# The lo parts of the transposed rows: made by TensorE in PSUM and copied by ScalarE

## The chip, the core and the metric

The kernel runs on one core of one Trainium2 chip. The metric is device microseconds for one launch. The kernel before took 539.26 us, the median of three runs (536.47 to 539.44).

## What is computed

4096 tokens go through a small language tower of width 256, in fp32. `h` is an embedding made from the bits of the token's number by three sine layers. Two blocks follow:

```python
h = h + attn(layernorm(h))     # a gated scan over the sequence, then a swiglu of width 768
h = h + ffn(layernorm(h))      # 256 -> 1024 -> 256, with a quantized piecewise-linear gelu
# attn: x = x + scan(sigmoid(g) * tanh(v), 0.001 + 0.998 * sigmoid(d))
#       x = x + (silu(xn @ W_gate.T) * (xn @ W_up.T)) @ W_out.T,  xn = rmsnorm(x)
# ffn:  quantize(pwl_gelu(quantize(x @ w1 + b1)) @ w2 + b2), in steps of 1/256
```

The ffn rounds to steps of 1/256, so its input is needed to nearly fp32 accuracy. TensorE's one-pass type, fp32r, keeps fewer bits. The kernel therefore splits an fp32 operand into a hi part in fp32r and a lo part, the remainder, and makes a product of three: hi by hi, hi by lo, lo by hi.

## The kernel before, in words

Rows are processed in 8 chunks of 512 tokens. Everything is laid out by hand: each engine runs its own list, and the lists meet at semaphores. Body i works on three chunks at once: the first part (embedding, first norm, scan, second norm) of chunk i, the gate, up and swiglu products and the first half of the ffn of chunk i-1, and the last half of the ffn of chunk i-2. Bodies 0, 1, 8 and 9 lack some of it; 2 to 7 are a loop body. On the engines, a body has this order:

- **PE**: embedding; six pairs of gate and up products with swiglu outputs between them (`gate_up`, `swiglu_out`); the products of the scan's inputs (`folded_product`); two quarters of the ffn's second product for chunk i-2 (`down` 0 and 1); transposes of the third norm of chunk i-1 into two PSUM banks (`to_columns`, t4); `down` 2; transposes of the scan's result (t2); eight f1 products of the ffn, b = 0 to 7, with `down` 3 behind b = 1; and, ahead of the last f1 product, the transposes of the second norm of chunk i (t3) into the same two banks.
- **ACT**: tanh of the gate and the hi parts of swiglu in the gate part; then `hi_parts` of t4 (two copies of 128x512, PSUM to fp32r), and for each f1 product the conversion to an int16 number (num 0 to 7, L795). Between them stand the squares of the second norm (L799), `segments` (L683) and `grid_values` (two gelus, L691 and L692; a pair of b is one q), and `hi_parts` of t3 behind num 5. The gelus of q = 1 end the body's list; q = 2 and 3 follow in the next gate part.
- **DVE**: in the gate part the multiplications of swiglu (L980, L984) and its lo parts (L971); then the scan and the norms; `lo_parts` of t4; the quantized sums of `down` (`final`); x2 from t2 (L1048); the second norm (L1059); `interpolate` of q = 0; `lo_parts` of t3; `slopes` of q = 1 (L896, L898, L901). A lo part is PSUM minus hi, one subtraction of 128x512 each (L890).
- **POOL** has small things of the norms. **SP** issues all loads in the beginning, the down weights (w2) last but one, and the stores.

Gate and up products of chunk i wait for both hi and lo of t3, the f1 products for both of t4. Both pairs of transposes use the banks `trb`, so the next user of a bank waits until lo has been read.

The staging places of the weights share one arena of SBUF with the buffers of the loop; before, w2 had a staging place under `num`, and `seg`, the int16 segment numbers, had three buffers.

## Time and profile before

| | |
|---|---|
| median of three runs | 539.26 us |
| the profiled execution | 539.21 us |
| its span, first to last instruction | 537.4 us |
| PE busy | 475.5 us |
| DVE busy | 428.9 us |
| ACT busy | 305.1 us |
| POOL busy | 127.1 us |
| mean granted clock of TensorE | 0.966 |

The span is what the views of the trace cover; the rest of the profiled time lies around it. Busy times are sums over the whole span, and an engine that is busy most of it need not be the one that others wait for at a given place. A timeline lists the instructions of an engine in order of time; the bracket behind one gives the idle time ahead of it and the engine and line that ended it. The chain of waits is followed back from the last instruction, so a stretch of it names the engine that set the pace there.

### The profile page before, as it was taken

The numbers are of one execution on the slowest core, as the hardware profiler recorded it, in microseconds if no ns is written. First come the engines' busy times: TensorE is split into PE (matmuls) and PEld (weight loads), VectorE is DVE, ScalarE is ACT, GpSimd is POOL, SyncE is SP. The second block draws the span as 40 slices with busy tenths as digits, with TensorE's granted clock in tenths as the row PEclk, the third lists the DMA queues.
The fourth block names the chain that finished last, engine by engine and source line by source line (L and its number), as shares of the span: only waits on it lengthen the run. The fifth ranks groups of instructions, "written<-read, shape, count | busy, mean of one in ns | idle before, by whom it ended". The sixth has DMA issues, their size and how long they took to land.

```text
span 537.4 us, 7555 instructions
## 1 busy us (share of the span) xinstructions
PE 475.5 (88%) x2548; PEld 394.2 (73%) x2548; DVE 428.9 (80%) x696; ACT 305.1 (57%) x484; POOL 127.1 (24%) x150
## 2 busy tenths in 40 slices
PE   7857898988899979989899889987999989998973
PEld 4335686777788769878788779876987878777863
DVE  5756768489977899689968997799968996897596
ACT  3876334695238824784458634892378435951390
POOL 1041542206032152206211512224220621100000
PEclk9985999999899999999999999999999989998987
DMA  8500000000001000100000000100010000000101
GB/s 264 177 1 1 0 1 0 2 0 2 1 1 39 2 0 2 40 0 0 0 20 19 0 0 0 39 0 0 0 39 0 0 0 17 22 1 1 40 0 39
DMA packets 7856, 10.35 MB, mean 19 GB/s; under 512 B 733, under 2 KB 6942, under 8 KB 7838
## 3 DMA queue, kind: packets, MB, share of 16 engines
q1 hardware_dynamic: 7838, 10.12, 5.8%
q8 instruction: 10, 0.16, 0.1%
q14 instruction: 8, 0.07, 0.0%
HBM read 5.93 MB, written 4.19 MB: 19 GB/s over the span
## 4 chain that ended last, share of the span: by engine, by line
PE 43%; DVE 33%; ACT 11%; issue 10%; POOL 1%; DMA 1%; ACTq 0%; DVEq 0%; POOLq 0%; SPq 0%
PE bank L497 15%; PE bank L528 8%; PE bank L517 6%; PE bank L484 6%; DVE arena L980 5%; DVE arena L898 5%; DVE sw_lo L971 4%; DVE arena L984 3%; DVE arena L907 3%; PE bank L490 3%; ACT arena L692 2%; DVE arena L901 2%; DVE st L931 2%; PE bank L444 2%; PE bank L628 2%
## 5 line engine op out<-in xcount | busy, mean ns | idle before, releaser
L517 PE MATMUL bank<-wout_hi,sw_hi 128*128 128x256 f32 x192 | 58.3, 304 | 27.8 <-ACT sw_hi L756 17.0
L497 PE MATMUL bank<-xt_a_hi,wgu_hi 128*128 128x512 f32 x192 | 76.4, 398 | 4.0 <-DVE xt_a_lo L890 1.6
L497 PE MATMUL bank<-xt_a_hi,wgu_lo 128*128 128x512 f32 x192 | 75.1, 391 | 0.0
L497 PE MATMUL bank<-xt_a_lo,wgu_hi 128*128 128x512 f32 x192 | 74.7, 389 | 0.0
L749 ACT ACTIVATE arena<-bank 128x512 f32<-128x512 f32 x48 | 28.6, 595 | 69.4 <-DVE sw_lo L971 57.3
L517 PEld LDWEIGHTS bank<-wout_hi,sw_hi 128*128 128x128 f32 x192 | 38.4, 200 | 34.8 <-ACT sw_hi L756 18.2
L898 DVE TENSOR_TENSOR arena<-arena 128x1024 f32<-128x1024 f32 x32 | 44.0, 1375 | 22.3 <-ACT arena L692 22.3
L795 ACT ACTIVATE arena<-bank,vecs 128x512 int16<-128x512 f32 x64 | 42.7, 680 | 32.9 <-PE bank L497 32.9
L517 PE MATMUL bank<-wout_lo,sw_hi 128*128 128x256 f32 x192 | 56.1, 292 | 0.0
L517 PE MATMUL bank<-wout_hi,sw_lo 128*128 128x256 f32 x192 | 56.1, 292 | 0.0
L528 PE MATMUL bank<-wf_hi,ffn 128*128 128x256 f32 x224 | 54.1, 282 | 0.0
L528 PE MATMUL bank<-wf_lo,ffn 128*128 128x256 f32 x224 | 53.5, 279 | 0.0
L497 PE MATMUL bank<-xt_b_hi,wf_hi 128*128 128x512 f32 x128 | 52.5, 410 | 0.7
L497 PE MATMUL bank<-xt_b_hi,wf_lo 128*128 128x512 f32 x128 | 50.6, 395 | 0.0
L497 PE MATMUL bank<-xt_b_lo,wf_hi 128*128 128x512 f32 x128 | 50.6, 395 | 0.0
L780 ACT ACTIVATE arena<-bank,vecs 128x512 f32<-128x512 f32 x48 | 32.8, 688 | 26.5 <-PE bank L484 26.4
L497 PEld LDWEIGHTS bank<-xt_a_hi,wgu_hi 128*128 128x128 f32 x192 | 36.2, 188 | 12.2 <-ACT arena L795 2.0
L756 ACT ACTIVATE sw_hi<-arena 128x512 fp32r<-128x512 f32 x48 | 30.0, 624 | 24.4 <-DVE arena L984 24.4
L528 PEld LDWEIGHTS bank<-wf_lo,ffn 128*128 128x128 f32 x224 | 42.1, 188 | 0.5
L528 PEld LDWEIGHTS bank<-wf_hi,ffn 128*128 128x128 f32 x224 | 42.0, 188 | 0.5
L497 PEld LDWEIGHTS bank<-xt_a_lo,wgu_hi 128*128 128x128 f32 x192 | 36.1, 188 | 7.8
L497 PEld LDWEIGHTS bank<-xt_a_hi,wgu_lo 128*128 128x128 f32 x192 | 36.2, 188 | 6.5
(125 smaller groups left out, 1133.7 us busy)
## 6 DMA issues: line engine op xcount, KB each, us to landing
out<-arena SPq DMA_DIRECT2D x7, 512.0 KB, 3.0
arena<-f_w SPq DMA_DIRECT2D x2, 1024.0 KB, 12.9
arena<-w_gu SPq DMA_DIRECT2D x1, 1536.0 KB, 8.2
arena<-w_gvd SPq DMA_DIRECT2D x1, 768.0 KB, 4.9
arena<-w_out SPq DMA_DIRECT2D x1, 768.0 KB, 9.9
out<-arena SPq DMA_DIRECT2D x2, 256.0 KB, 2.2
arena<-ids SPq DMA_DIRECT2D x2, 128.0 KB, 3.5
arena<-w_sine SPq DMA_DIRECT2D x1, 192.0 KB, 3.7
```

The source lines that it names most:

```text
L484: mm = pe.matmul(dst, lhs, rhs, start=n == 0, stop=n == len(terms) - 1)
L490: mm = pe.transpose(trb[k][:, t * P:(t + 1) * P], src[:, t, k * P:(k + 1) * P], ident[:])
L497: mm = pe.matmul(dst, lhs, rhs, start=n == 0, stop=n == len(terms) - 1)
L517: mm = pe.matmul(dst, lhs[:, a, rows_], rhs[:, f, :], start=f == 0 and n == 0 and t % 2 == 0, stop=f == FS - 1 and n == 2 and t % 2 == 1, ...
L528: mm = pe.matmul(mmb[use % 4][:, t % 2 * D:(t % 2 + 1) * D], ffn[:, b, t * P:(t + 1) * P], wf2[e][:, b, :], start=b == 0 and e == 0, stop= ...
L749: nc.scalar.activation(th[:, f % 2], mmb[(GU0 + 2 * f) % 4][:], ACT.Tanh, scale=0.5).then_inc(th_rdy[0], 1)
L756: nc.scalar.activation(sw_hi[:, (f - 1) % RA], th[:, (f - 1) % 2], ACT.Copy).then_inc(sw_hi_rdy[0], 1)
L780: nc.scalar.activation(gvd[:, g, k], mmb[(GVD0 + n) % 4][:], ACT.Tanh, bias=gvd_b[:, g, k:k + 1], scale=1.0 if g == 1 else 0.5).then_inc(g ...
L795: nc.scalar.activation(num[:, b], src, ACT.Identity, bias=f1_b[:, b:b + 1]).then_inc(num_rdy[0], 1)
L898: V.tensor_tensor(g[:, 1], g[:, 1], g[:, 0], ALU.subtract).then_inc(diff_rdy[0], 1)
L971: V.tensor_tensor(sw_lo[:, f % RA], th[:, f % 2], sw_hi[:, f % RA].bitcast(F32), ALU.subtract).then_inc(sw_lo_rdy[0], 1)
L980: V.scalar_tensor_tensor(out=th[:, f % 2], in0=th[:, f % 2], scalar=1.0, in1=gate, op0=ALU.add, op1=ALU.mult).then_inc(sg_rdy[0], 1)
```

## The change

The lo parts of the transposed rows are no longer subtractions on DVE. After ACT has copied the hi part, PE adds minus the identity times hi to what lies in the bank (`subtract_hi`, two matmuls of 128x512 without a start), which leaves lo there, and ACT copies it (`lo_parts`, now in its list). For this the transposes of a bank start an accumulation once, at the first block, and two more semaphores are needed (`r3_mm`, `r4_mm`). Minus the identity is made once at the beginning. On PE, `down` 3 moves from behind f1 product 1 to behind the subtraction of t4. On ACT, `lo_parts` of t4 stands behind `hi_parts` of t4, that of t3 behind num 7 and ahead of the gelus of q = 1. The new matrix takes space: `seg` has two buffers, and w2 is staged where h3 lies, so its load waits until the sines are done, and the first writing of h3 waits until w2 is split.

```diff
-RM = 3
+RM = 2
...
-        st_w2 = arena[:, 16896:18944]
+        st_w2 = place["h3"]
...
+                if name == "w2":
+                    sp.wait_ge(s_tok_y, 3 * NPAIR)
...
             def to_columns(src, done):
                 for k in range(KD):
                     for t in range(NT):
-                        mm = pe.transpose(trb[k][:, t * P:(t + 1) * P], src[:, t, k * P:(k + 1) * P], ident[:])
+                        mm = pe.matmul(trb[k][:, t * P:(t + 1) * P], src[:, t, k * P:(k + 1) * P], ident[:], start=t == 0,
+                                       stop=t == NT - 1, is_transpose=True, skip_group_check=True)
                     mm.then_inc(done[0], 1)
+
+            def subtract_hi(c, hi, hi_done, done):
+
+                for k in range(KD):
+                    wait(pe, hi_done, c, k + 1)
+                    pe.matmul(trb[k][:], minus[:], hi[0][:, k], start=False, stop=True,
+                              skip_group_check=True).then_inc(done[0], 1)
...
-                if first == NCH:
+                if active(first, 2) and first < NCH:
+                    down(i, first, 2)
+                if active(first, 1):
+                    if first == 1:
+                        pe.wait_ge(s_minus, 1)
+                    subtract_hi(i - 1, xtb, t4_hi, r4_mm)
+                if active(first, 2) and first <= NCH:
                     down(i, first, 3)
-                elif active(first, 2) and first < NCH:
-                    down(i, first, 2)
                 if first == 1:
                     keep_warm(rowb[1], WARM[3], sines3[:, 0])
                 if active(first, 1):
-                    wait(pe, t4_hi, i - 1, KD)
                     wait(pe, t4_lo, i - 1, KD)
...
-                    if b == 1 and active(first, 2) and first < NCH:
-                        down(i, first, 3)
                     if b == FF - 2 and active(first, 0):
                         wait(pe, xn2_rdy, i, 1)
                         to_columns(xn, t3_mm)
+                if active(first, 0):
+                    if first == 0:
+                        pe.wait_ge(s_minus, 1)
+                    subtract_hi(i, xta, t3_hi, r3_mm)
...
+            def lo_parts(c, mm, dst, done):
+                for k in range(KD):
+                    wait(act, mm, c, k + 1)
+                    nc.scalar.activation(dst[1][:, k], trb[k][:], ACT.Copy).then_inc(done[0], 1)
...
+            nc.scalar.activation(minus[:], ident[:], ACT.Copy, scale=-1.0).then_inc(s_minus, 1)
...
                 if active(first, 1):
                     hi_parts(i - 1, t4_mm, xtb, t4_hi)
+                    lo_parts(i - 1, r4_mm, xtb, t4_lo)
...
+                if active(first, 0):
+                    lo_parts(i, r3_mm, xta, t3_lo)
                 if active(first, 1):
                     grid_values(i - 1, FP - 1 if first == NCH else 1)
...
-            def lo_parts(c, hi_done, dst, done):
-                for k in range(KD):
-                    wait(dve, hi_done, c, k + 1)
-                    V.tensor_tensor(dst[1][:, k], trb[k][:], dst[0][:, k].bitcast(F32), ALU.subtract).then_inc(done[0], 1)
...
+                    if first == 1:
+                        dve.wait_ge(s_whi, 5)
+                        dve.wait_ge(s_wlo_p, 1)
...
-                    lo_parts(i - 1, t4_hi, xtb, t4_lo)
...
-                    lo_parts(i, t3_hi, xta, t3_lo)
```

PE in the loop body, from the transposes of t4 (L490 before, L496 now) to the first f1 product (`xt_b_hi,wf_hi`). `wf_hi,ffn` and `wf_lo,ffn` are `down`, eight pairs to a quarter; `ident,arena` of L628, now L645, is t2. Before:

```order
L490 MATMUL bank<-ident,arena 128x128 x7
...
L528 MATMUL bank<-wf_hi,ffn 128x256
L528 MATMUL bank<-wf_lo,ffn 128x256
L242 ISA [waits t4_lo,t4_hi]
L628 MATMUL bank<-ident,arena 128x128 [waits scan_rdy]
L628 MATMUL bank<-ident,arena 128x128 x7
L242 REGISTER_ALU
L497 MATMUL bank<-xt_b_hi,wf_hi 128x512 [waits gvd_th]
```

With the change:

```order
L496 MATMUL bank<-ident,arena 128x128 x7
...
L246 REGISTER_ALU
L504 MATMUL bank<-xt_b_hi,minus_ident 128x512 [waits t4_hi] x2
L542 MATMUL bank<-wf_hi,ffn 128x256
L542 MATMUL bank<-wf_lo,ffn 128x256
...
L645 MATMUL bank<-ident,arena 128x128 x7
...
L511 MATMUL bank<-xt_b_hi,wf_hi 128x512 [waits gvd_th]
```

Two matmuls and a whole quarter of `down` now stand between `down` 2 and t2. Behind f1 product 1 that quarter is gone.

ACT at the end of body 1, from num 4 and 5 to the gelus of q = 1. Before:

```order
L795 ACTIVATE arena<-bank,vecs 128x512 [waits f1_mm] x2
L677 ACTIVATE xt_a_hi<-bank 128x512 [waits t3_mm] x2
L795 ACTIVATE arena<-bank,vecs 128x512 [waits f1_mm] x2
L691 ACTIVATE arena<-arena 128x1024 [waits seg_rdy]
L692 ACTIVATE arena<-arena,quarter 128x1024
```

With the change:

```order
L821 ACTIVATE arena<-bank,vecs 128x512 [waits f1_mm] x2
L696 ACTIVATE xt_a_hi<-bank 128x512 [waits t3_mm] x2
L821 ACTIVATE arena<-bank,vecs 128x512 [waits f1_mm] x2
L701 ACTIVATE xt_a_lo<-bank 128x512 [waits r3_mm] x2
L715 ACTIVATE arena<-arena 128x1024 [waits seg_rdy]
L716 ACTIVATE arena<-arena,quarter 128x1024
```

The two copies of lo stand between num 7 and the gelus, and wait for the subtraction on PE.

## Rows read from the trace of the kernel before

**Rows 1.** The page, part 1: busy time, share of the span, instructions.
```profile
PE 475.5 (88%) x2548; PEld 394.2 (73%) x2548; DVE 428.9 (80%) x696; ACT 305.1 (57%) x484; POOL 127.1 (24%) x150
```

**Rows 2.** Lines, DVE: op, out<-in, count | busy, mean ns | idle before.
```profile
L890 DVE TENSOR_TENSOR xt_b_lo<-bank,xt_b_hi 128x512 fp32r<-128x512 f32 x16 | 10.3, 686 | 2.3 <-ACT xt_b_hi L677 1.9
...
L890 DVE TENSOR_TENSOR xt_a_lo<-bank,xt_a_hi 128x512 fp32r<-128x512 f32 x16 | 10.3, 683 | 1.4 <-ACT xt_a_hi L677 1.4
```

**Rows 3.** Chain of waits, bodies 1, 4, 8: start, length, what.
```profile
95.06 1.72 PE bank L429 x4
...
274.12 2.80 PE bank L497 x12
...
276.92 1.90 PE bank L528 x16
...
286.19 0.87 PE bank L490 x8
...
502.32 1.82 PE bank L528 x16
```

**Rows 4.** Timeline, ACT, body 4: start, length, line, operation [idle before].
```profile
275.56 0.69 ACT L795 ACTIVATE arena<-bank,vecs 128x512 int16<-128x512 f32 x1 [3.61 <-PE bank L497]
...
280.24 0.69 ACT L795 ACTIVATE arena<-bank,vecs 128x512 int16<-128x512 f32 x1 [0.57 <-PE bank L497]
...
283.53 1.15 ACT L683 ACTIVATE arena<-arena,floor_t 128x1024 int16<-128x1024 int16 x1
...
286.66 1.09 ACT L677 ACTIVATE xt_a_hi<-bank 128x512 fp32r<-128x512 f32 x2 [0.83 <-PE bank L490]
...
288.50 0.69 ACT L795 ACTIVATE arena<-bank,vecs 128x512 int16<-128x512 f32 x1 [0.18 <-PE bank L497]
...
290.04 1.14 ACT L692 ACTIVATE arena<-arena,quarter 128x1024 f32<-128x1024 int16 x1
...
291.70 0.60 ACT L749 ACTIVATE arena<-bank 128x512 f32<-128x512 f32 x1 [0.52 <-PE bank L497]
```

**Rows 5.** Timeline, DVE, bodies 1, 4 and 7 to 8.
```profile
120.91 0.69 DVE L980 SCALAR_TENSOR_TENSOR arena<-arena,bank 128x512 f32<-128x512 f32 x1 [0.75 <-ACT arena L749]
...
288.16 1.28 DVE L890 TENSOR_TENSOR xt_a_lo<-bank,xt_a_hi 128x512 fp32r<-128x512 f32 x2
...
291.21 1.22 DVE L898 TENSOR_TENSOR arena<-arena 128x1024 f32<-128x1024 f32 x1 [1.43 <-ACT arena L692]
...
296.25 0.70 DVE L910 TENSOR_SCALAR ffn<-arena 128x1024 fp32r<-128x1024 f32 x1
...
297.44 0.69 DVE L980 SCALAR_TENSOR_TENSOR arena<-arena,bank 128x512 f32<-128x512 f32 x1 [0.49 <-ACT arena L749]
...
465.99 1.23 DVE L898 TENSOR_TENSOR arena<-arena 128x1024 f32<-128x1024 f32 x1 [1.42 <-ACT arena L692]
```

**Rows 6.** Timeline, ACT, bodies 0, 1 and 8.
```profile
27.63 0.63 ACT L708 ACTIVATE sines<-arena 128x512 f32<-128x512 f32 x1 [0.46 <-DVE arena L841]
...
46.65 3.70 ACT L654 ACTIVATE wf_hi<-arena 128x2048 fp32r<-128x2048 f32 x2
...
94.75 1.09 ACT L677 ACTIVATE xt_b_hi<-bank 128x512 fp32r<-128x512 f32 x2 [3.60 <-PE bank L490]
...
115.08 0.60 ACT L749 ACTIVATE arena<-bank 128x512 f32<-128x512 f32 x1 [0.69 <-PE bank L497]
...
501.92 1.09 ACT L677 ACTIVATE xt_b_hi<-bank 128x512 fp32r<-128x512 f32 x2 [11.65 <-PE bank L490]
```

**Rows 7.** Timeline, PE, body 1.
```profile
65.91 0.50 PE L497 MATMUL bank<-xt_a_hi,wgu_hi 128*128 128x512 f32 x1 [1.31 <-DVE arena L980]
```

**Rows 8.** The page, part 6: operation, count, KB each, us to landing.
```profile
arena<-f_w SPq DMA_DIRECT2D x2, 1024.0 KB, 12.9
```

**Rows 9.** Windows: busy PE, PEld, DVE, ACT, POOL; granted clock, DMA, GB/s.
```profile
317.00:320.30 3.30, 3.13 (x25) 3.16 (x26) 3.17 (x6) 0.72 (x2) 0.00 (x0) 1.00 0.00 0
432.80:437.30 4.50, 4.43 (x25) 4.46 (x26) 3.63 (x5) 0.63 (x1) 0.00 (x0) 0.66 0.00 0
```

More of the change, by code:

```diff
@@ L72, in sem @@
             return ctx.enter_context(nc.semaphore(name))
-        arena = sb("arena", [P, 18944])
+        arena = sb("arena", [P, 18432])
         place = {}
@@ L78, in tower @@
         for name, size in (("h", 1024), ("x", 1024), ("x2", 1024), ("xn", 1024), ("x3", 1024),
-                           ("h3", 2048), ("gvd", 3072), ("seg", 1536), ("th", 1024),
+                           ("h3", 2048), ("gvd", 3072), ("seg", 1024), ("th", 1024),
                            ("grid", 4096), ("num", 2048)):
@@ L104, in tower @@
         st_w1 = arena[:, 14848:16896]
-        st_w2 = arena[:, 16896:18944]
-        assert used == 18944 and 5 * 1024 + 2048 + 3072 == 10240
+        st_w2 = place["h3"]
+        assert used == 18432 and 5 * 1024 + 2048 + 3072 == 10240
         bits_i = arena[0:2 * BITS, 0:2048].bitcast(I32)
@@ L137, in tower @@
         ident = sb("ident", [P, P])
+        minus = sb("minus_ident", [P, P], F32R)
         vecs = sb("vecs", [P, 3 + 5 * KD + FF])
@@ L175, in tower @@
         s_const = sem("const_ready")
+        s_minus = sem("minus_ready")
         s_mask = sem("mask_ready")
@@ L204, in tower @@
             ("gu_mm", 2 * FS), ("out_mm", FS), ("t4_mm", KD), ("f1_mm", FF), ("f2_mm", 2)))
+        r3_mm, r4_mm = (stage(n, KD) for n in ("r3_mm", "r4_mm"))
         x3_rdy, h_rdy, xs_hi, gvd_th, sq_rdy, t3_hi = (stage(n, k) for n, k in (
@@ L1037, in body @@
                     V.tensor_copy(carry[:], gate_t[:, :, CH - 1]).then_inc(carry_rdy[0], 1)
-                if active(first, 1):
-                    lo_parts(i - 1, t4_hi, xtb, t4_lo)
                 if active(first, 2):
@@ L1062, in body @@
                     interpolate(i - 1, 0)
-                if active(first, 0):
-                    lo_parts(i, t3_hi, xta, t3_lo)
                 if active(first, 1) and first < NCH:
```

## The prediction, made before the kernel had run

> **What bounds the kernel now.** I read the page first: PE is busy 88% of the span, DVE 80%, ACT 57% [rows 1]. By that alone DVE is the engine to relieve. So I asked next, in the chain of waits and in the timelines of one steady body (i = 4, of the six alike, i = 2 to 7, that run all three chunks), who waits for whom. What the reader is to see there:
>
> - From the last two swiglu outputs to the last f1 product PE is the chain, without a gap: down products, transposes, f1 products [rows 3].
> - ACT follows the f1 products one by one (num 0 to num 7, with squares, segments and gelus between them) and has three gaps, of 0.57, 0.83 and 0.18 us, in which it waits for PE [rows 4].
> - DVE, once it has the gelus of pair 1, runs the gate part with almost no gap until PE takes over again. But ahead of that it waits: 1.43 us for ACT's second gelu of pair 1, and 0.49 us for ACT's tanh of f = 1 [rows 5]. The lo parts that the change takes off DVE lie ahead of these waits. So at this place it is ACT that sets when DVE goes on, and DVE's work before it is free.
>
> **What the change does to each engine.**
>
> *DVE* loses 32 subtractions, 10.3 us for each of the two stages, 20.6 us in all [rows 2]. In a steady body the pair for chunk i lies just ahead of the 1.43 us wait, which grows by what the pair took. The pair for chunk i-1 lies ahead of waits for transposes and for down. I put the gain at 0. From the other side it could be a whole pair in each of seven bodies; that is a rival below.
>
> *PE* gets four matmuls of 128x512 a body. The nearest row is the f1 products of the same shape and type: 12 in 2.80 us, so 0.233 us each in a stream [rows 3]. Two stand ahead of the f1 products, +0.47 us on the chain. Two stand behind product 7, where ACT is still busy, and cost nothing. Down number 3 moves from behind f1 product 1 to ahead of the transposes of the scan and of product 0: 1.90 us [rows 3]. For PE that is no more work, but product 0, and so ACT's num 0, comes 1.90 + 0.47 = 2.37 us later, while products 0 to 7 then follow each other without down between them. The wait for lo of chunk i-1 is covered by down number 3: two copies, about 1.1 us, against 1.90.
>
> *ACT* gets four copies of 128x512 out of PSUM a body. The nearest row is the pair of hi copies, which has the same form: 1.09 us, some 1.0 us from start to start [rows 4]. The first pair stands ahead of num 0, where ACT waited 3.6 us for PE anyway: free. The second pair stands behind num 7 and **ahead of the two gelus of pair 1**, for which DVE already waits.
>
> So for a steady body, counted at the second gelu (start 290.04): num 0 is 2.37 us later. ACT takes up its three gaps, which vanish because product 7 now ends before ACT gets to it. From num 0 to num 7 ACT has 288.50 - 275.56 less its gaps, 11.1 us of work; PE needs seven products of 1.40 us and 0.87 us of transposes [rows 3], 10.7 us. The gaps are 0.57 + 0.83 + 0.18 = 1.58 us and 0.1 us more each, since an activation overlaps the next by about that (the one at 283.53 lasts 1.15 us, the next starts after 1.05): 1.88 us. The lo pair adds 1.0 us. 2.37 - 1.88 + 1.0 = **1.49 us later**. From there two paths lead to DVE's first multiplication of f = 1. On ACT the tanh of f = 0 waited 0.52 us for PE (0.62 with the overlap), which is taken up: 0.87 us. On DVE the wait of 0.49 us (0.59) is taken up: 0.90 us [rows 4, 5]. Behind it DVE has no idle time to give. So **0.90 us for each of bodies 2 to 6**, 4.5 us. PE is not later than this: its subtraction and the embedding end when lo is done, and the first gate product needs only 1.4 us, while ACT is still in the gelus. Bounds for one body: if the first lo pair or a wait between engines costs 0.5 us that I count at nothing, 1.4; if the copies overlap better and the subtractions hide, 0.5.
>
> Body 7 has no embedding behind it. ACT goes straight from the gelu to tanh, and DVE's multiplication of f = 1 follows without a wait; DVE had waited 1.42 us at the gelu [rows 5], and all of 1.49 us is passed on: 1.5 us.
>
> Body 1 has no down products. The subtraction must wait for hi: the hi pair ends at 94.75 + 1.09 = 95.84, the second subtraction 0.23 us later, against the warm-up matmuls at 95.06 [rows 3, 6]: +1.0 us, and these matmuls (1.72 us) cover lo. ACT has no gap to take up there before the gelus and adds 1.0 us of lo. From 2.0 us the tanh gives back its 0.69 us, 0.8 with overlap, and DVE its 0.75 us, 0.85 [rows 5, 6]: **1.2 us**.
>
> Body 8 has only one down product behind the transposes, in both kernels. It covered hi and lo; now hi is bare. Hi ends at 501.92 + 1.09 = 503.01, plus 0.23, against 502.32 [rows 3, 6]: **0.95 us**. From there on DVE's four interpolations follow ACT's first gelu directly, so all of it is passed on.
>
> Body 0: the subtractions stand ahead of the embedding and wait for hi, so PE comes to the first gate product about 1.1 us later, by the terms of body 1. It had 1.31 us of room before f = 2, where it waited for a multiplication on DVE [rows 7], and DVE has dropped a pair ahead of that. I take 0, within -0.3 and +0.5.
>
> *The down weights* are loaded once the sines are done, about 28 us in [rows 6]. The longest landing of such a load is 12.9 us [rows 8], queued behind others. That makes 41 us, and ACT converts the two f weights from 46.65 us on [rows 6]: 5 us of cover, so 0. On SP's queue only the down bias and the stores stand behind that wait, and the bias is first used in body 1. If the cover were gone, ACT and all of body 0's end would wait. Two segment buffers in place of three add only waits of ACT on its own earlier gelus, and turning the identity is one small activation while the loads run: 0.
>
> The sum: 4.5 + 1.5 + 1.2 + 0.95 = 8.15 us. The profiled execution took 539.21 us (span 537.4 and 1.8 around it), 0.05 under the median of the three runs, 539.26. 539.2 + 8.15 = **547.4 us**, 1.5% slower.
>
> **The rivals.**
>
> 1. *DVE is the bound and its relief counts (faster).* The place is the second difference of gelus: if DVE's next work could start as soon as DVE is free, the lo pair of chunk i, 1.28 us [rows 5], some 1.2 from start to start, would come off the path in seven bodies: -8.4 us, 530.8. It decides only if ACT's gelus of pair 1 are ready before DVE is. Against it: DVE waits there for ACT, and ACT gets more work. 8%. The Trainium skill, Perfetto Trace Analysis, Identifying the Most-Contended Engine and Optimizing Scalar/DVE Operations, speaks for this rival: improve the engine of highest occupancy, and where DVE is saturated, moving work to Scalar may help. By that rule, taken by itself, the 20.6 us of DVE would come off, 518.6 us. The rows of the wait speak against it: at 80% DVE is not saturated at the place where the work is taken away.
>
> 2. *The delay is smaller (no change that can be told).* Steady bodies at their lower bound of 0.5 us give 2.0 us back, and the slow stretches of swiglu outputs do not come back in the shifted kernel. In one of these the granted clock is 0.66 and PE is busy 4.43 us with what takes 3.13 us at 1.00 in another body [rows 9]; two such stretches among bodies 2 to 7 are 2.6 us. Together 4.6 us less: 542.8. For it: the profiled kernel itself has such a stretch in some bodies only, and one run of three was 536.47. 12%.
>
> 3. *More is late than counted.* Each steady body at its upper bound, 1.4 us, or a slow stretch of 1.3 us in more bodies, since PE's waits before the swiglu outputs stay as long: 2.5 to 6.5 us more, 550 to 554. 12%.
>
> That the subtractions stay on DVE is excluded by the order of its instructions; that transposes slow down by no longer starting anew for each block I put at 0, since the f1 products accumulate at full pace.
>
> **Numbers.** My forecast has 68%, own range 544 to 551. The range to hold 8 in 10 takes in most of rivals 2 and 3: 541 to 553. About 1%, 5.4 us, is what can be told from no change here, so slower begins at 544.7. Slower: nearly all of the forecast but its low end, and rival 3, 0.71. Within 1%: the low end and rival 2, 0.21. Faster: rival 1, 0.08.
>
> **What would show it.** In the timeline of ACT for a steady body: num 0 some 2.4 us later after hi than before, no gap from num 0 to the second gelu of pair 1, two copies ahead of the gelus, no wait before the tanh of f = 0. On DVE: the wait at the difference of pair 1 grows from 1.4 to over 3 us, the wait at f = 1 nearly vanishes, the wait for down number 3 moves to the scan's transposes. A steady body, from one pair of last swiglu outputs to the next, grows by about 0.9 us. PE's busy time rises by some 7 us, DVE's falls by 20, ACT's rises by 19. I am wrong if ACT still has gaps between num 0 and num 7, if PE rather than ACT is what the first tanh waits for, or if the gate part on DVE comes out shorter than before.

## The result, and the profile after

The changed kernel took 549.23 us (median of four runs, 548.69 to 549.35) against 538.63 us for the kernel before in the same comparison: ratio 1.0224, 95% interval 1.0183 to 1.0264, so about 2% slower. Ratios here and below are taken from the fast runs alone and are not quotients of the medians (here 1.0197), and one run of `t3_on_dve` below, 556.82 us at a granted clock of 0.825, was a slow one. So the change costs 10.6 us by the medians and some 12 us by the ratio; the sums below go by the medians. The profiled execution took 549.27 us, its span is 546.6 us against 537.4 us, and the mean granted clock is 0.962 against 0.966. The page, part 1, after (before: [rows 1]):

```profile
PE 487.6 (89%) x2580; PEld 402.2 (74%) x2580; DVE 404.1 (74%) x664; ACT 319.3 (58%) x517; POOL 129.2 (24%) x150
```

DVE lost 24.8 us of work, ACT gained 14.2 us and PE 12.1 us. The engine that was relieved did not set the pace where the work was taken away.

One steady body shows it. This is body 4 as in [rows 4, 5], now with all names moved down by some lines: `num` is L821, hi L696, lo L701, the gelus L715 and L716, tanh L774. The timeline of ACT (start, length, engine, line, operation, idle before it and what ended it):

```profile
283.02 0.69 ACT L821 ACTIVATE arena<-bank,vecs 128x512 int16<-128x512 f32 x1 [3.31 <-PE bank L511]
...
292.50 1.08 ACT L696 ACTIVATE xt_a_hi<-bank 128x512 fp32r<-128x512 f32 x2
293.45 1.28 ACT L821 ACTIVATE arena<-bank,vecs 128x512 int16<-128x512 f32 x2
294.59 1.11 ACT L701 ACTIVATE xt_a_lo<-bank 128x512 fp32r<-128x512 f32 x2
295.55 1.11 ACT L715 ACTIVATE arena<-arena 128x1024 f32<-128x1024 int16 x1
296.49 1.20 ACT L716 ACTIVATE arena<-arena,quarter 128x1024 f32<-128x1024 int16 x1
297.71 0.60 ACT L774 ACTIVATE arena<-bank 128x512 f32<-128x512 f32 x1
```

From num 0 to the tanh ACT has no gap left; before, three gaps of 0.57, 0.83 and 0.18 us and 0.52 us ahead of the tanh stood in this stretch [rows 4]. To compare two bodies I count from the start of the last 24 swiglu matmuls on PE, which is 264.60 here and 259.40 before. Num 0 comes at 18.42 instead of 16.16, 2.26 us later. The second gelu comes at 31.89 instead of 30.64, 1.25 us later. The tanh comes at 33.11 instead of 32.30, 0.81 us later.

The timeline of DVE, same body (L1072 is x2, L921 the difference of gelus, L1003 the multiplication by tanh):

```profile
281.18 1.29 DVE L1072 SCALAR_TENSOR_TENSOR arena<-bank,arena 128x512 f32<-128x512 f32 x2 [3.19 <-PE bank L645]
...
289.74 1.86 DVE L921 TENSOR_TENSOR arena<-arena 128x1024 f32<-128x1024 f32 x1 [1.49 <-ACT arena L716]
...
297.73 1.23 DVE L921 TENSOR_TENSOR arena<-arena 128x1024 f32<-128x1024 f32 x1 [2.54 <-ACT arena L716]
...
303.45 0.69 DVE L1003 SCALAR_TENSOR_TENSOR arena<-arena,bank 128x512 f32<-128x512 f32 x1
```

The wait for ACT's gelu of pair 1 grew from 1.43 us [rows 5] to 2.54 us. The wait of 0.49 us for tanh of f = 1 is gone. The multiplication stands at 38.85 from the mark instead of 38.04, 0.81 us later, and the next mark follows: 323.14 - 264.60 = 58.54 us for a body in which the clock stayed full, against 57.77 us before.

What a body costs depends on more than its queues, though. The table gives the start (us) of each such group of 24 matmuls, by body; behind it, in brackets, how long the group took, where that is more than the usual 3.1 us. All columns are read from timelines of PE.

| body | before | after | before, kept warm | after, kept warm | gelus early, kept warm |
|---|---|---|---|---|---|
| 2 | 140.93 (4.35) | 144.86 | 142.78 | 142.33 | 144.09 |
| 3 | 201.48 | 203.40 (4.37) | 200.79 | 200.89 | 200.92 |
| 4 | 259.40 | 264.60 | 258.71 | 259.42 | 257.58 |
| 5 | 317.17 | 323.14 (4.57) | 316.47 | 317.95 | 314.17 |
| 6 | 375.10 | 383.19 | 374.40 | 376.45 | 370.82 |
| 7 | 432.87 (4.42) | 441.73 | 432.17 | 435.00 | 427.38 |
| 8 | 490.35 (4.60) | 498.85 | 488.35 | 492.13 | 482.22 |

The last three columns are experiments, told below. Between marks, a body that begins with a long group takes 1.3 to 2.8 us more than one of its kind that does not. Both kernels have such groups, in other bodies.

In body 1 the change found a clock fall that the kernel before did not have there. PE, after (L496 transposes, L504 the subtraction, L435 the matmuls that keep PE warm, L645 t2), and the two stretches with a low clock (columns as in [rows 9]):

```profile
94.38 1.09 PE L496 MATMUL bank<-ident,arena 128*128 128x128 f32 x8 [1.83 <-DVE arena L988]
95.90 1.19 PE L504 MATMUL bank<-xt_b_hi,minus_ident 128*128 128x512 f32 x2 [0.42 <-ACT xt_b_hi L696]
96.89 2.91 PE L435 MATMUL bank<-sines,ident 128*128 128x512 f32 x4
99.63 1.04 PE L645 MATMUL bank<-ident,arena 128*128 128x128 f32 x8
```

```profile
96.00:101.00 5.00, 5.00 (x17) 3.08 (x18) 0.67 (x2) 1.33 (x3) 0.00 (x0) 0.70 0.00 0
116.00:121.00 5.00, 5.00 (x16) 3.75 (x15) 2.81 (x3) 3.70 (x8) 0.00 (x0) 0.66 0.00 0
```

Before, PE in the same place, and the first of the two windows (the granted clock was 1.00 in the second as well):

```profile
93.97 1.09 PE L490 MATMUL bank<-ident,arena 128*128 128x128 f32 x8 [1.83 <-DVE arena L965]
94.90 1.88 PE L429 MATMUL bank<-sines,ident 128*128 128x512 f32 x4
96.83 1.06 PE L628 MATMUL bank<-ident,arena 128*128 128x128 f32 x8
```

```profile
96.00:101.00 5.00, 4.95 (x24) 3.57 (x23) 2.02 (x4) 1.66 (x6) 0.00 (x0) 1.00 0.00 0
```

The warming matmuls (two in the program, of which the trace keeps four records) took 2.91 us here and 1.88 us before. From the transposes to t2 it is 5.25 us here and was 2.86 us.

### The profile page after: what moved, and what is told of

It is laid out like the page before. It is cut to its first block, busy times and chain, and to the rows that moved or that the text cites. A ratio compares the mean times of both kernels' runs of the same rounds, so it can differ in the third digit from the quotient of the medians.

```text
span 546.6 us, 7622 instructions
## 1 busy us (share of the span) xinstructions
PE 487.6 (89%) x2580; PEld 402.2 (74%) x2580; DVE 404.1 (74%) x664; ACT 319.3 (58%) x517; POOL 129.2 (24%) x150
## 4 chain that ended last, share of the span: by engine, by line
DVE 27%; PE 24%; ACT 17%; issue 12%; POOL 1%; DVEq 0%; ACTq 0%; POOLq 0%
PE bank L542 8%; DVE arena L921 5%; DVE arena L1003 5%; PE bank L531 4%; PE bank L490 4%; ACT arena L821 4%; DVE sw_lo L994 4%; DVE arena L1007 3%; DVE arena L930 3%; ACT arena L716 3%; PE bank L511 3%; ACT arena L715 2%; ACT bank L825 2%; DVE st L954 2%; DVE arena L924 2%
## 5 line engine op out<-in xcount | busy, mean ns | idle before, releaser
L511 PE MATMUL bank<-xt_a_hi,wgu_hi 128*128 128x512 f32 x192 | 76.7, 400 | 1.9 <-ACT xt_a_lo L701 1.7
L511 PE MATMUL bank<-xt_a_hi,wgu_lo 128*128 128x512 f32 x192 | 75.5, 393 | 0.0
L511 PE MATMUL bank<-xt_a_lo,wgu_hi 128*128 128x512 f32 x192 | 75.2, 392 | 0.0
L774 ACT ACTIVATE arena<-bank 128x512 f32<-128x512 f32 x48 | 28.6, 595 | 67.9 <-PE bank L511 38.9
L921 DVE TENSOR_TENSOR arena<-arena 128x1024 f32<-128x1024 f32 x32 | 42.9, 1341 | 32.3 <-ACT arena L716 32.3
L821 ACT ACTIVATE arena<-bank,vecs 128x512 int16<-128x512 f32 x64 | 41.9, 681 | 27.5 <-PE bank L511 27.5
L511 PE MATMUL bank<-xt_b_hi,wf_hi 128*128 128x512 f32 x128 | 51.7, 404 | 0.0
L511 PE MATMUL bank<-xt_b_hi,wf_lo 128*128 128x512 f32 x128 | 50.5, 394 | 0.0
L511 PE MATMUL bank<-xt_b_lo,wf_hi 128*128 128x512 f32 x128 | 50.5, 394 | 0.0
L511 PEld LDWEIGHTS bank<-xt_a_hi,wgu_hi 128*128 128x128 f32 x192 | 36.5, 190 | 10.8 <-issue 3.8
L511 PEld LDWEIGHTS bank<-xt_a_lo,wgu_hi 128*128 128x128 f32 x192 | 36.3, 189 | 7.9
L1003 DVE SCALAR_TENSOR_TENSOR arena<-arena,bank 128x512 f32<-128x512 f32 x48 | 32.5, 677 | 12.2 <-ACT arena L774 12.2
```

Source lines behind the costliest of these rows:

```text
L511: mm = pe.matmul(dst, lhs, rhs, start=n == 0, stop=n == len(terms) - 1)
L774: nc.scalar.activation(th[:, f % 2], mmb[(GU0 + 2 * f) % 4][:], ACT.Tanh, scale=0.5).then_inc(th_rdy[0], 1)
L821: nc.scalar.activation(num[:, b], src, ACT.Identity, bias=f1_b[:, b:b + 1]).then_inc(num_rdy[0], 1)
L921: V.tensor_tensor(g[:, 1], g[:, 1], g[:, 0], ALU.subtract).then_inc(diff_rdy[0], 1)
L1003: V.scalar_tensor_tensor(out=th[:, f % 2], in0=th[:, f % 2], scalar=1.0, in1=gate, op0=ALU.add, op1=ALU.mult).then_inc(sg_rdy[0], 1)
```

## Experiments

Times are medians; each ratio is to the kernel before in the same comparison, whose median was 536.48, 535.32 and 535.05 us in the three of them. They came in the order below. In the expectations and here, theory Q says that the queues of ACT and PE set the end, theory P that PE's added matmuls are the cost, and theory D that DVE sets the end. `lo_sub` in the edits is DVE's subtraction.

### Lo of chunk i on DVE again (t3_on_dve)

The changed kernel, but with its subtractions and copies for t3 taken out, and DVE's in their old place:

```diff
-                    subtract_hi(i, xta, t3_hi, r3_mm)
...
-                    lo_parts(i, r3_mm, xta, t3_lo)
...
+                    lo_sub(i, t3_hi, xta, t3_lo)
```

> The changed kernel, but the lo parts of t3 are subtracted on DVE again, and PE's subtraction and ACT's copies for t3 are gone; t4 stays as changed. Theory Q (ACT's queue: the copies of lo of t3 ahead of the gelus of q = 1, and the later num 0, set when DVE gets these gelus): in a steady body num 0 is still 2.4 us later, the three gaps of ACT give back 1.9, and the rest is taken up by the waits before tanh and the multiplication of f = 1, so a steady body is as in the kernel before. What is left is body 1 (about 1.8 us), body 8 (1.2) and body 7 (0.5): 541 to 543 us. Theory P (PE's added matmuls are the cost, 0.94 us a body): half of them are gone, so half of the loss stays: about 544. Theory D (taking work off DVE helps, the loss is elsewhere): DVE gets 10 us back, so no faster than the changed kernel, 549.

Measured: 547.56 us (median without the run of 556.82), ratio 1.0183 (1.0116 to 1.0251). Theories Q and P missed: nearly all of the loss stays. By the number alone theory D, with 549, came nearest; a later run, `dve_pair_more`, tells against it. A steady body is 321.36 - 262.44 = 58.92 us, longer than with lo on ACT. DVE, then PE and ACT, in the body that follows (L912 is lo, L920 the difference, L511 here the first gate product, L770 the tanh):

```profile
347.98 1.87 DVE L920 TENSOR_TENSOR arena<-arena 128x1024 f32<-128x1024 f32 x1 [1.48 <-ACT arena L712]
...
353.01 1.28 DVE L912 TENSOR_TENSOR xt_a_lo<-bank,xt_a_hi 128x512 fp32r<-128x512 f32 x2
```

```profile
354.53 0.49 PE L511 MATMUL bank<-xt_a_hi,wgu_hi 128*128 128x512 f32 x1 [0.90 <-DVE xt_a_lo L912]
```

```profile
356.29 0.60 ACT L770 ACTIVATE arena<-bank 128x512 f32<-128x512 f32 x1 [1.32 <-PE bank L511]
```

Num 0 is late because `down` 3 stands ahead of it. So the gelus of pair 0 are late, DVE's interpolation with them, and lo, which stands behind it on DVE, holds the gate products and through them the tanh. The path has changed: not ACT's list but DVE's order. In the kernel before, DVE's subtraction is free; behind a late num 0 it is not.

### Lo of chunk i-1 on DVE again, and down 3 back (t4_on_dve)

```diff
-                    subtract_hi(i - 1, xtb, t4_hi, r4_mm)
-                if active(first, 2) and first <= NCH:
-                    down(i, first, 3)
...
+                    if b == 1 and active(first, 2) and first < NCH:
+                        down(i, first, 3)
...
-                    lo_parts(i - 1, r4_mm, xtb, t4_lo)
...
+                    lo_sub(i - 1, t4_hi, xtb, t4_lo)
```

> The changed kernel, but the lo parts of t4 are subtracted on DVE again and down 3 stands behind f1 product 1 as in the kernel before; t3 stays as changed. Theory Q: num 0 is where it was, the lo copies of t3 put 1.0 us in front of the gelus, the waits before tanh and the multiplication of f = 1 take up 0.6: +0.4 us in each of bodies 2 to 6, +1.0 in body 7, +0.2 in body 1: 541 to 543 us. Theory P: half of the loss, 544. In this theory and in Q the first kernel of this set and this one together give less than the whole loss only in Q, where the two share ACT's slack.

Measured: 538.52 us, ratio 1.0032 (0.9992 to 1.0072), which is below the 541 to 543 us that theory Q gave and the 544 of theory P. What remains of the change here, subtraction and copies of t3, costs little: body 3 is 256.83 - 198.58 = 58.25 us, 0.33 more than the same body before, and bodies 4 to 6 are 0.34 to 0.41 longer; theory Q had 0.4. Theory P, which would split the loss evenly between this run and the one above, falls. No group of swiglu matmuls was long in this execution, though PE stood idle for 2.45 us ahead of them as in the others.

### Down 3 back, all else as changed (down3_back)

```diff
-                if active(first, 2) and first <= NCH:
+                if first == NCH:
                     down(i, first, 3)
...
+                    if b == 1 and active(first, 2) and first < NCH:
+                        down(i, first, 3)
```

> The changed kernel with down 3 behind f1 product 1 again, as in the kernel before. Theory Q: the lo copies of t4 are bare, so PE stands about 1.0 us and all f1 products come 1.5 us later than before; ACT's gaps stay, as products are as far apart as before; with 1.0 us of lo copies and 0.6 given back a steady body is 1.9 us longer than before and 1.1 us longer than in the changed kernel: 554 to 557 us. Rival (moving down 3 ahead of num 0 is what makes ACT late, 1.9 us a body): moving it back makes the kernel faster than the changed one, 538 to 545.

Measured: 558.56 us, ratio 1.0393 (1.0339 to 1.0447), 1.6 us above the range that theory Q gave; the rival, 538 to 545, falls. PE at t2, and ACT at the hi parts:

```profile
342.93 1.09 PE L645 MATMUL bank<-ident,arena 128*128 128x128 f32 x8 [1.02 <-ACT xt_b_lo L703]
```

```profile
356.56 1.09 ACT L698 ACTIVATE xt_a_hi<-bank 128x512 fp32r<-128x512 f32 x2 [0.82 <-PE bank L496]
```

Without `down` 3 as cover PE stands idle for lo (1.02 us), and ACT's gaps behind num 0 are back (0.82 us here). The second gelu comes at 34.66 us from the mark, less 1.49 for the long group, 33.17: 1.28 us later than in the changed kernel. In this execution the groups of bodies 3 to 7 took 4.6 us each. The one steady body without, body 2, took 203.67 - 143.90 = 59.77 us, 1.2 us more than in the changed kernel, where theory Q had 1.1. So the move of `down` 3 belongs to the change: it is a loss by itself, and pays for the wait that lo on ACT brings.

### Two more subtractions on DVE (dve_pair_more)

The kernel before, with a second pair of subtractions of the same size right behind lo of chunk i, in bodies 1 to 7, into a buffer that is free there:

```diff
                     lo_parts(i, t3_hi, xta, t3_lo)
+                    if first:
+                        for k in range(KD):
+                            V.tensor_tensor(xn[:, 2 * k:2 * k + 2].rearrange("p t d -> p (t d)"),
+                                            xta[0][:, k].bitcast(F32), xta[0][:, k].bitcast(F32), ALU.subtract)
```

> The kernel before, with two more subtractions of 128x512 on DVE right behind the lo parts of t3 in bodies 1 to 7, into rows that are not used at that time: the suspected cost of DVE at this place, doubled. Theory Q: DVE waits there 1.4 us for ACT's gelu, so a pair of 1.2 us costs nothing: 537 to 540, the wait shrinks to 0.2 to 0.3 us. Theory D (DVE is the bound at this place): +1.2 us in seven bodies, 547.

Measured: 536.29 us, ratio 0.9986 (0.9952 to 1.0021). DVE at the difference of pair 1:

```profile
346.84 1.22 DVE L898 TENSOR_TENSOR arena<-arena 128x1024 f32<-128x1024 f32 x1 [0.23 <-ACT arena L692]
```

The wait shrank from 1.43 us [rows 5] to 0.23 us and nothing followed. DVE has a whole pair of slack at this place: its work there costs nothing, so taking it away has nothing to give. Theory D, which priced the pair at 8.4 us, falls.

### The places in SBUF alone (memory_alone)

The kernel before with two segment buffers, w2 staged under h3, its load behind the sines, and h3's first writer behind the split of w2: the lines of the change itself.

> The kernel before with only the change's use of memory: two segment buffers, the down weights staged where h3 lies and loaded once the sines are done, the waits that this needs. Every theory that puts the cost into the work of the engines: no change, within 1 us of the kernel before. If the late load costs (it runs while PE folds the embedding's weights): 1 us or more slower.

Measured: 536.43 us, ratio 0.9998 (0.9961 to 1.0034). This part of the change is free.

### Down 3 moved alone (down3_moved)

The kernel before with `down` 3 ahead of t2 and of product 0; lo stays on DVE:

```diff
-                if first == NCH:
+                if active(first, 2) and first < NCH:
+                    down(i, first, 2)
+                if active(first, 2) and first <= NCH:
                     down(i, first, 3)
-                elif active(first, 2) and first < NCH:
-                    down(i, first, 2)
...
-                    if b == 1 and active(first, 2) and first < NCH:
-                        down(i, first, 3)
```

> The kernel before with only down 3 moved ahead of the scan's transposes and of f1 product 0, as in the change; lo parts stay on DVE. Theory Q as in the prediction: num 0 is 1.9 us later, ACT's gaps give back 1.9, no change at the gelus of q = 1: 536 to 538. Theory Q2 (after the run with t3 on DVE): the gelus of q = 0 can be made up for by one gap only, 0.66 us, so DVE's interpolation of q = 0 is 1.2 us late, the lo parts of t3 queue behind it on DVE, and gate and up products wait for them: 0.8 to 1.2 us more in each steady body, 541 to 544.

Measured: 541.84 us, ratio 1.0095 (1.0063 to 1.0127). Bodies 4 and 5, with a full clock, took 316.61 - 258.15 = 58.46 and 375.19 - 316.61 = 58.58 us: 0.69 and 0.65 more than the same bodies before (57.77 and 57.93). I had said in the prediction that ACT's three gaps take up 1.88 of the 2.37 us. They do on ACT, but the interpolation of pair 0 and lo behind it on DVE are not reached by that. As in the first experiment, PE's first gate product waits for lo (L888 here); before it did not:

```profile
289.39 0.49 PE L497 MATMUL bank<-xt_a_hi,wgu_hi 128*128 128x512 f32 x1 [0.92 <-DVE xt_a_lo L888]
```

So this move alone costs about as much per body as the whole change.

### Gelus of pair 1 ahead of hi, in the kernel before (before_gelu_early)

An attempt at a better kernel: since DVE waits for the gelus of pair 1, they go ahead of `hi_parts` of t3, and `segments` of pair 2 goes to the end of the body.

```diff
-GRID = ((2, 0), (2, 1)), ((3, 0),), ((3, 1),), (), (), (), ()
+GRID = ((2, 1),), ((3, 0),), ((3, 1),), (), (), (), ()
...
+                    if b == 5 and active(first, 1) and first < NCH:
+                        grid_values(i - 1, 1)
                     if b == 5 and active(first, 0):
                         hi_parts(i, t3_mm, xta, t3_hi)
...
-                if active(first, 1):
-                    grid_values(i - 1, FP - 1 if first == NCH else 1)
+                if active(first, 1) and first < NCH:
+                    segments(i - 1, 2)
+                if first == NCH:
+                    grid_values(i - 1, FP - 1)
```

> The kernel before with two steps moved in ACT's list: the gelus of q = 1 stand ahead of the hi copies of t3 (they were behind num 7), and the segments of q = 2 at the end of the body (they were behind the embedding). Nothing is added or taken away. Theory Q and Q2 (ACT's order sets when DVE goes on): DVE no longer waits for the gelus of q = 1, the multiplication of f = 0 is 1.1 us earlier, the tanh of f = 1 1.15 us earlier: -1.1 us in seven bodies, 528 to 531. Theory P or D: 536, no change.

Measured: 534.95 us, ratio 0.9971 (0.9935 to 1.0008), no gain that can be told; expected were 7 us. The wait did vanish. DVE, lo, the int16 step and the difference of pair 1:

```profile
289.41 1.29 DVE L894 TENSOR_TENSOR xt_a_lo<-bank,xt_a_hi 128x512 fp32r<-128x512 f32 x2
290.62 0.42 DVE L900 TENSOR_SCALAR arena<-arena 128x1024 int16<-128x1024 int16 x1
290.95 1.22 DVE L902 TENSOR_TENSOR arena<-arena 128x1024 f32<-128x1024 f32 x1
```

But in this execution the group of swiglu matmuls was long in every body from 3 to 7 (body 5 at 317.06, 4.63 us), and a body took 58.1 us. The one steady body without a long group, body 2, took 200.82 - 143.99 = 56.83 us. A window over one of them (the columns of [rows 9]):

```profile
317.00:322.00 5.00, 4.94 (x27) 4.88 (x28) 3.81 (x6) 0.63 (x1) 0.00 (x0) 0.66 0.00 0
```

Of TensorE's two levels, 2.4 and 1.2 GHz, most of this window ran at the lower. In this execution the clock took what ACT gave.

### The same in the changed kernel (after_gelu_early)

> The changed kernel with the same two steps moved in ACT's list. Theory Q: the copies of lo of t3 no longer stand in front of the gelus of q = 1; what is left is that gate and up products wait for lo. Tanh of f = 1 about 1.7 us earlier in seven bodies than in the changed kernel: -12 us, 536 to 539 by the time of before in this call. If the work itself (P: PE's matmuls, ACT's copies) is the cost whatever the order: 546 to 549.

Measured: 563.48 us, ratio 1.0487 (1.0416 to 1.0558). This missed by 25 us, in sign too. In body 4, ACT's hi parts and PE behind them:

```profile
301.01 1.08 ACT L696 ACTIVATE xt_a_hi<-bank 128x512 fp32r<-128x512 f32 x2
```

```profile
301.65 0.98 PE L504 MATMUL bank<-xt_a_hi,minus_ident 128*128 128x512 f32 x2 [1.47 <-ACT xt_a_hi L696]
302.48 2.50 PE L455 MATMUL bank<-wemb,arena 65*128 65x256 f32 x8
304.45 0.95 PE L511 MATMUL bank<-xt_a_hi,wgu_hi 128*128 128x512 f32 x1
```

Hi comes 11.46 us after num 0 (289.55), against 9.48 us in the changed kernel. In the changed kernel the embedding and the gate products stand behind the subtraction, which needs hi: PE, ahead by then, waits 1.47 us, and the first gate product comes 14.90 us after num 0 instead of 12.92. That is 1.98 us, and the two steady bodies without a long group are 60.72 and 60.51 us, 2.0 longer than 58.54. The three with one are 61.9 to 62.1 us, so a part of the 14 us between the two kernels is the clock; behind the wait it fell in body 3 too (0.72 from 240 to 245 us). In the kernel before nothing on PE waits for hi ahead of the embedding. The same reorder is harmless in one kernel and dear in the other, since the change put a PE instruction behind ACT's hi.

### Keeping TensorE busy ahead of the last swiglu outputs

PE stands idle for 2.45 us there, in both kernels. Two fp32 matmuls whose result nobody reads (four records in the trace) fill 1.7 us of it:

```diff
                 if active(first, 1):
+                    keep_warm(trb[1], 2, sines3[:, 0])
                     swiglu_out(i - 1, FS - 2)
                     swiglu_out(i - 1, FS - 1)
```

In the kernel before:

> The kernel before, with two matmuls of the identity with 128x512 (about 1.7 us at the full clock) put into TensorE's idle time of 2.45 us ahead of the last two swiglu outputs of every body. In the traces so far the last 24 matmuls of that stage took 3.11 us in most bodies and 4.4 to 4.6 us in three of them, at a granted clock of about 0.66, and a body with such a stretch was 1.5 to 2.8 us longer. Theory W (the clock falls because TensorE stands idle there, and falls nowhere else if it does not): no slow stretch, all seven at 3.11 us, and the time 3 to 6 us below the kernel before of the same call, 530 to 533 where that is 536. Rival V (the clock falls as often whatever runs in that place, or falls in another place instead): within 1.5 us of the kernel before, with three or so slow stretches there or elsewhere.

In the changed kernel:

> The changed kernel with the same two matmuls. Theory Q (the change costs 0.8 us in each steady body through the queues, more in bodies 1 and 8, and the slow stretches of the two kernels are as many and as dear): 549 less 3 to 6 us, 543 to 546, so that it stays 10 to 13 us above the other kernel with these matmuls; steady bodies 58.5 us. Rival C (a good part of the 10.6 us is the clock, which the change made fall more often): the distance to the other kernel with these matmuls shrinks to 5 us or less.

In the kernel with the gelus early:

> The kernel before with the gelus of the second block ahead of the hi parts of the transposed rows, the segment at the body's end, and the two matmuls. Without them every body from 2 to 6 had a slow stretch of 4.6 us instead of 3.11, and was 58.1 us long. Theory W: bodies of 56.6 us, no slow stretch, 525 to 530. Rival V: 533 to 537 as without the matmuls, bodies of 58 us.

And, in the changed kernel without these, the warming matmuls of body 1 ahead of the subtraction instead of behind it:

> The changed kernel; in body 1 alone the four warming matmuls go ahead of the subtractions instead of behind them. Theory B (body 1 lost 2.6 us instead of the 1.0 that the rows gave because TensorE waited for the hi part and then ran subtraction and warming matmuls at a low clock): subtraction pair about 0.6 us instead of 1.19, warming matmuls 1.7 us instead of 2.7, the transposes that follow (99.63 us) 0.8 to 1.8 us earlier, first product of body 1 the same, and the total lower by about 1 us, 548. Rival (the 2.6 us are the chain of ScalarE and TensorE of these transposes, whatever the clock): the transposes at 99.4 us or later, total within 0.5 us.

Measured:

| kernel | us | ratio to before (95%) |
|---|---|---|
| before, kept warm | 538.26 | 1.0045 (1.0018 to 1.0071) |
| after, kept warm | 542.92 | 1.0169 (1.0123 to 1.0215) |
| gelus early, kept warm | 530.04 | 0.9900 (0.9867 to 0.9932) |
| after, body 1 reordered | 547.15 | 1.0240 (1.0198 to 1.0282) |

In all three that are kept warm, every group took 3.1 us (the table of the first section). PE in the kernel before with them (L429), and a window over the group:

```profile
313.87 1.88 PE L429 MATMUL bank<-sines,ident 128*128 128x512 f32 x4
316.47 0.36 PE L517 MATMUL bank<-wout_hi,sw_hi 128*128 128x256 f32 x1 [0.73 <-ACT sw_hi L757]
```

```profile
316.40:319.80 3.40, 3.33 (x26) 3.32 (x27) 3.27 (x5) 0.63 (x1) 0.00 (x0) 1.00 0.00 0
```

So in these three executions the clock stayed at its full level in that place: none of their 21 groups was long. Of the 77 groups in the other eleven traces, where PE stands idle ahead of them, 32 were. Idle time alone does not decide it, since `t4_on_dve` had the same wait of 2.45 us and no long group.

The kernel before did not get faster by the matmuls, but 0.45% slower, and no trace shows why: the profiled execution, 535.85 us, was the fastest of its nine. Its trace has a low clock in the beginning, where the trace of the kernel before has none. The window from 10 to 20 us in this kernel, and then in the kernel before:

```profile
10.00:20.00 10.00, 9.65 (x15) 3.35 (x14) 8.94 (x23) 8.28 (x14) 0.00 (x0) 0.70 1.05 381
```

```profile
10.00:20.00 10.00, 9.21 (x14) 3.07 (x13) 7.39 (x20) 6.79 (x12) 0.00 (x0) 1.00 1.03 371
```

Nothing ties that fall to the added matmuls: three kernels without them have it (`memory_alone` 0.75, `down3_moved` 0.76, `t3_on_dve` 0.74), the kernel with the gelus early and kept warm does not (1.00), and the group of body 1 comes no later behind it (81.8 to 83.9 us with it, 82.6 to 85.3 without). Theory W was right about the place and wrong about the time of this kernel. Of the rival, that the falls come elsewhere, the trace shows one in body 1 (0.76 from 116 to 121 us).

The two together are what the kernel before should have: with the gelus early and kept warm its bodies are 56.7 us (314.17 to 370.82 is 56.65), the wait of 1.4 us on DVE is gone, and it is 1.0% under the kernel before. That is the fastest of all that were run.

In the changed kernel the matmuls took 549.23 to 542.92 us, across two comparisons; the ratios, 1.0224 and 1.0169, differ by half of that, and their intervals overlap. Theory Q had 543 to 546 and 10 to 13 us of distance to the other kept-warm kernel, the rival at most 5 us: it is 4.66. Both are partly right. The bodies are 58.5 us, as Q says; but a part of the 10.6 us is not the queues. The traces of the two kept-warm kernels differ by 5.1 us of span, and even there the clock is not quite equal: the other one has a fall of its own in body 1 (the one from 116 to 121 us, 0.8 us), and its beginning is 0.6 us longer. With these set right it is 6.5 us, as the table of the next section adds up.

Body 1 reordered, PE (L435 now ahead of L504):

```profile
94.54 1.09 PE L496 MATMUL bank<-ident,arena 128*128 128x128 f32 x8 [1.83 <-DVE arena L988]
95.47 1.88 PE L435 MATMUL bank<-sines,ident 128*128 128x512 f32 x4
96.79 1.03 PE L504 MATMUL bank<-xt_b_hi,minus_ident 128*128 128x512 f32 x2
98.77 1.09 PE L645 MATMUL bank<-ident,arena 128*128 128x128 f32 x8 [0.95 <-ACT xt_b_lo L701]
```

From the transposes to t2 it is 4.23 us instead of 5.25, 1.0 us less, as theory B expected; the subtractions took 1.03 us, not the 0.6 expected. The total does not show it: 547.15 us is a ratio of 1.0240, against 1.0224 without the reordering. In the trace body 1 took 58.94 us, 2.23 less than in the changed kernel, but the group of body 2 was a long one. The order is not the whole of it, as the changed kernel kept warm shows: with the warming matmuls behind the subtraction, and the clock at 1.00 from 96 to 101 us, it is 98.37 - 94.40 = 3.97 us. So it is the clock, and the same waits of 1.83 and 0.42 us stood ahead of it in both. Still, the clock fell here in all four kernels that have the subtraction ahead of the warming matmuls and no added ones (0.70, 0.88, 0.79 and 0.72 from 96 to 101 us in the changed kernel, `t3_on_dve`, `down3_back` and the changed kernel with the gelus early), and in none of the other ten (1.00). What makes the clock fall in one execution and not in another is not settled by these runs.

## Why the prediction was right, and where it was not

The forecast was 547.4 us, and 549.23 was measured. Its steps against the traces, in us. The third column is the difference of the two profiled spans; the last is what the change costs where the clock was full on both sides, or nearly the same (0.91 and 0.90 in bodies 8 and 9): the two kept-warm kernels for bodies 2 to 9, the changed kernel kept warm against the kernel before for body 1. A body counts from mark to mark; in the last column body 1 counts from the end of its group, which took 3.43 us in the kept-warm kernel and 3.04 us in the kernel before.

| stretch | forecast | profiles before and after | full clock |
|---|---|---|---|
| beginning to body 1's last swiglu output | 0 | +0.42 | |
| body 1 | 1.2 | +3.51 | +0.96 |
| bodies 2 to 6 | 4.5 | +4.93 | +3.28 |
| body 7 | 1.5 | -0.36 | +0.95 |
| bodies 8 and 9 | 0.95 | +0.70 | +1.32 |
| sum | 8.15 | +9.20 | +6.51 |

The rest of the 10.6 us, beside the span, is the time around it: 549.27 - 546.6 = 2.67 us against 539.21 - 537.4 = 1.81.

- **DVE's relief is worth nothing: right for the kernel before, not for the changed order.** A second pair on DVE moved nothing (ratio 0.9986). Rival 1 fell. The Trainium skill, Perfetto Trace Analysis, Identifying the Most-Contended Engine, would relieve the engine of highest occupancy; no gain followed here, with DVE 24.8 us less busy and the kernel 2.2% slower. But with num 0 late, lo on DVE is on the path: 58.92 us a body with it, 58.54 without.
- **Num 0 later by 2.37: right**, 2.26 measured.
- **ACT's gaps give 1.88 back, lo adds 1.0, 1.49 at the gelus: close**, 1.25 measured; then 0.81 at the tanh against 0.87, and 0.81 at DVE's multiplication against 0.90. Steady bodies came out at 0.66 (mean of five at full clock) to 0.77 against 0.90. The path is the one that was forecast: no gap on ACT, no wait ahead of the tanh and none at f = 1.
- **The wait at the difference of pair 1 grows to over 3 us: too much**, 2.54, since the interpolation of pair 0 is late as well. The path through DVE's lo, which that lateness opens when lo stays on DVE, was not seen at all; only `down3_moved` and `t3_on_dve` showed it.
- **Body 7, 1.5: mis-sized**, 0.95 at full clock. I took the 1.49 of the gelus as passed on whole; it was 1.28 in body 7 of the kept-warm kernels, and some more was given back.
- **Body 8, 0.95: mis-sized**, 1.32. From the transposes to the first interpolation it is 11.52 us against 10.28 in the kept-warm kernels, 1.24 more. The step gave the second subtraction 0.23 us, its pace in a stream, where it stands alone behind a wait and takes some 0.5. The transposes also came 0.38 us later from the mark, and 0.30 was given back behind. The chain of waits after:

```profile
509.32 0.60 ACT xt_b_hi L696
509.92 0.04 issue
509.97 0.99 PE bank L504 x2
510.95 1.81 PE bank L542 x16
```

- **Body 1, 1.2: close for the queues, wrong for the time.** At full clock it is 0.96, and t2 comes 1.1 us later against a forecast of 1.0. In the changed kernel's profile it is 3.51, since the clock fell twice there. The two windows of the first section, in the changed kernel kept warm:

```profile
96.00:101.00 5.00, 5.00 (x22) 3.38 (x23) 1.29 (x2) 1.50 (x4) 0.00 (x0) 1.00 0.02 3
116.00:121.00 5.00, 5.00 (x24) 4.12 (x23) 3.97 (x5) 4.94 (x9) 0.00 (x0) 1.00 0.00 0
```

- **The clock: not in the sum.** I priced the long swiglu groups in rivals 2 and 3, by the number of them in other bodies, and let the forecast carry none. Of the 2.7 us between 6.51 and 9.20 the falls in body 1 make up 2.55; the falls that changed places in the other bodies nearly cancel (+1.65, -1.31 and -0.62), and the beginning has 0.42. So the total of 8.15 against 10.6 hides two errors of opposite sign, and that it came so near is in part luck: the queues cost 1.6 us less than forecast, and what was not in the sum 4.1 us more, the clock first of all, then 0.9 us around the span and 0.5 us by which the medians differ from the profiled runs. By the ratio, some 12 us, the part that was not in the sum is larger still.
- **Busy times: PE +7, DVE -20, ACT +19 forecast**, +12.1, -24.8 and +14.2 measured. Of DVE's, 4.3 us are told in the last section; PE's includes the same matmuls run at a lower clock.
- **The down weights and the two segment buffers, 0: right**, ratio 0.9998 alone. Body 0 came out 0.4 us late in the end.

## What to carry to other kernels

An engine at 80% that waits at the very place where its work is taken away gives nothing back: look at the wait behind the work, not at the busy share, and double the work there to see whether it is free. A move that is absorbed on one engine can still be late on another: after pricing a shift on the engine that follows, walk the other consumers of the same result (here the interpolation of pair 0 and lo behind it). And idle time on TensorE can have a second price, a lower clock in the work behind it, as in 32 of 77 groups here, so two kernels should be compared body by body with the granted clock beside each body.

## What the runs showed of the hardware

In these traces a DVE instruction is held by one on POOL, or holds it, and the one that starts first goes on. Before, in body 0, DVE's split of the down weights started 0.19 us behind POOL's (two separate timelines, DVE first):

```profile
58.70 6.56 DVE L884 SCALAR_TENSOR_TENSOR wf_lo<-arena,wf_hi 128x2048 fp32r<-128x2048 f32 x1
```

```profile
58.51 4.59 POOL L417 TENSOR_TENSOR wf_lo<-arena,wf_hi 128x2048 fp32r<-128x2048 f32 x1
```

After, DVE's came first, and POOL's multiplication, 2.36 us before, became the long one:

```profile
57.05 2.28 DVE L912 SCALAR_TENSOR_TENSOR wf_lo<-arena,wf_hi 128x2048 fp32r<-128x2048 f32 x1
```

```profile
57.21 4.34 POOL L418 TENSOR_TENSOR arena<-arena 128x1024 f32<-128x1024 f32 x1 [1.25 <-DVE arena L1083]
```

The same instruction takes 6.56 or 2.28 us; 4.3 of the 24.8 us by which DVE is less busy are this. All 14 traces fall into the two cases: 6.56 or 6.57 us in eight, where POOL's started some 0.19 us earlier, and 2.28 or 2.29 in six, where DVE's came first. The Trainium skill, SBUF — State Buffer, Who interferes with whom, says that DVE and GpSimd share a pair of ports as an exclusive lock, that a DVE instruction with two SBUF inputs contends for it with a GpSimd instruction that reads SBUF, and that the order of issue decides which of them blocks; these rows agree with that.
